# Four MoE layers on one core: running sums of the routing by VectorE scans, rounding in one instruction, other filler run lengths

## The edit

In layer 0 the running sums over 16 experts were made by four shifted adds each, in buffers with a zeroed front; they become one `tensor_tensor_scan` each over all 80 elements, in which the constant `goes_on` (0 at the first expert of a tile, else 1) multiplies the sum so far. A second copy of the comparison `equal` and two memsets of GpSimd go. In layers 0 to 2 the ends of the experts' stretches (`ends`) were a multiplication by a triangular constant and a reduction; they become one scan. In all four layers, adding and subtracting ROUND becomes one instruction. The filler runs around `list_rows` change from 34 and 10 products to 27 and 14 in layer 0, and from 19 to 17 in layer 1. The constants `upto7`, `upto8` and `upto16` go and `goes_on` comes, so the loaded constants are 289 columns narrower.

```diff
@@ -89,9 +89,9 @@
     ("ident", P), ("half", 2), ("minus_half", 2), ("is_patch", TILES), ("is_cls", TILES), ("valid", TILES), ("ones", P), ("before", P), ("headmask", HPT), ("headmask4", 4), ("vmask37", HEADS), ("vmask16", HEADS),
     ("decay", 2 * SEQ), ("sparse", 2 * SEQ), ("causal", 3 * SEQ), ("cos1", SEQ), ("sin1", SEQ), ("cos2", SEQ),
     ("sin2", SEQ), ("pe", TILES * D),
-    ("earlier8", 64), ("earlier7", 49), ("upto7", 49), ("within", P),
-    ("token_no", 2 * TILES), ("slot_no", 4), ("tile_from", 20), ("tile_no", 40), ("spare", 40), ("upto8", 64),
-    ("upto16", 256), ("in_halves", 2 * HCH)])
+    ("earlier8", 64), ("earlier7", 49), ("within", P),
+    ("token_no", 2 * TILES), ("slot_no", 4), ("tile_from", 20), ("tile_no", 40), ("spare", 40),
+    ("goes_on", TILES * L0_E), ("in_halves", 2 * HCH)])
 
 
 FIRST_CONST = CONST_AT["ones"][0]
@@ -164,8 +164,7 @@
     c["tile_from"] = np.tile(np.arange(20, dtype=f)[None] * 32, (P, 1))
     c["tile_no"] = np.tile(np.arange(40, dtype=f)[None], (P, 1))
     c["spare"] = (np.arange(40)[None] * P + i128[:, None]).astype(f)
-    for e in (16, 8, 7):
-        c[f"upto{e}"] = np.tile((np.arange(e)[None] <= np.arange(e)[:, None]).astype(f).reshape(1, -1), (P, 1))
+    c["goes_on"] = np.tile((np.arange(TILES * L0_E) % L0_E > 0).astype(f)[None], (P, 1))
     for e in (8, 7):
         lower = (np.arange(e)[None] < np.arange(e)[:, None]).astype(f)
         c[f"earlier{e}"] = np.tile(lower.reshape(1, -1), (P, 1))
@@ -2281,7 +2280,6 @@
                 pick = sb(f"{tag}_pick", [P, top, TILES, E], where=st)
                 picked = sb(f"{tag}_picked", [P, top, TILES, E], where=st)
                 over = sb(f"{tag}_over", [P, E, steps], where=st)
-                upto = sb(f"{tag}_upto", [P, E, E], where=st)
                 count, ends, starts = (sb(f"{tag}_{n}", [P, E], where=st) for n in ("count", "ends", "starts"))
                 past = sb(f"{tag}_past", [NT, E], where=st)
                 number = sb(f"{tag}_number", [NT, 1], where=st)
@@ -2327,8 +2325,8 @@
                 else:
                     gate_sb = sb(f"{tag}_gate_sb", [P, 2, H], where=st)
                 if many:
-                    wide = TILES * 2 * E
-                    fronts = [w_sb[:, i * wide:(i + 1) * wide].rearrange("p (t e) -> p t e", t=TILES) for i in range(3)]
+                    flat = [w_sb[:, i * TILES * E:(i + 1) * TILES * E] for i in range(4)]
+                    equal, so_far, picks, nth = (f.rearrange("p (t e) -> p t e", t=TILES) for f in flat)
                     best = sb(f"{tag}_best", [P, TILES, 8], where=st)
                     above = sb(f"{tag}_above", [P, TILES, E], where=st)
                     higher = sb(f"{tag}_higher", [P, TILES], where=st)
@@ -2431,9 +2429,6 @@
                     @block.gpsimd
                     def _(pool):
                         pool.memset((chosen[:, TILES, :] if CE == E else chosen[:, :, :]).bitcast(F32), 0.0).then_inc(s_zero, 1)
-                        if many:
-                            for front in fronts[0:2]:
-                                pool.memset(front[:, :, 0:E], 0.0).then_inc(s_zero, 1)
                         if MT * P > H:
                             pool.memset(hid[:, :, H:], 0.0).then_inc(s_pad, 1)
                         pool.wait_ge(s_in, 1)
@@ -2529,9 +2524,9 @@
                         else:
                             stay_awake(pe, 12)
                             count_chosen()
-                            stay_awake(pe, 34 if many else 19)
+                            stay_awake(pe, 27 if many else 17)
                             list_rows()
-                            stay_awake(pe, 10 if many else 22)
+                            stay_awake(pe, 14 if many else 22)
                             turn(0)
                             pe.wait_ge(s_expert, 1)
                         pe.wait_ge(s_all, all_ready)
@@ -2778,36 +2773,26 @@
                                 signal(dve.tensor_scalar(pick[:, i, :, :], rank[:, :, :], float(i), None, ALU.is_equal))
                             wait()
 
-                        def running_sum():
-                            shift, src, dst = 1, fronts[0], fronts[1]
-                            while shift < E:
-                                link(dve.tensor_tensor(dst[:, :, E:], src[:, :, E:], src[:, :, E - shift:2 * E - shift],
-                                                       ALU.add))
-                                shift, src, dst = 2 * shift, dst, src
-                            return src[:, :, E:]
-
                         def by_limit():
                             for t in range(TILES):
                                 signal(dve.max(best[:, t, :], score[:, t, :]))
                             wait()
                             limit = spread(best[:, :, top - 1], "p (t o) -> p t o", [P, TILES, E], o=1)
-                            dve.wait_ge(s_zero, 3)
-                            equal = fronts[2][:, :, E:]
                             signal(dve.tensor_tensor(equal, score, limit, ALU.is_equal))
-                            signal(dve.tensor_tensor(fronts[0][:, :, E:], score, limit, ALU.is_equal))
                             link(dve.tensor_tensor(above[:, :, :], score, limit, ALU.is_gt))
                             signal(dve.tensor_reduce(higher[:, :], above[:, :, :], AX.X, ALU.add))
-                            so_far = running_sum()
+                            link(dve.tensor_tensor_scan(flat[1], const("goes_on"), flat[0], 0.0, ALU.mult, ALU.add))
                             link(dve.tensor_tensor(so_far, so_far, spread(higher[:, :], "p (t o) -> p t o",
                                                                           [P, TILES, E], o=1), ALU.add))
                             link(dve.scalar_tensor_tensor(out=equal, in0=so_far, scalar=float(top), in1=equal,
                                                           op0=ALU.is_le, op1=ALU.mult))
-                            link(dve.tensor_tensor(fronts[0][:, :, E:], above[:, :, :], equal, ALU.add))
-                            link(dve.tensor_tensor(chosen[:, 0:TILES, :], fronts[0][:, :, E:], valid, ALU.mult))
+                            link(dve.tensor_tensor(picks, above[:, :, :], equal, ALU.add))
+                            dve.wait_ge(s_zero, 1)
+                            link(dve.tensor_tensor(chosen[:, 0:TILES, :], picks, valid, ALU.mult))
                             dve.sem_inc(s_chosen, 1)
-                            slot = running_sum()
+                            link(dve.tensor_tensor_scan(flat[3], const("goes_on"), flat[2], 0.0, ALU.mult, ALU.add))
                             wide = [P, top, TILES, E]
-                            link(dve.tensor_tensor(pick[:, :, :, :], spread(slot, "p (a t) e -> p a t e", wide, a=1),
+                            link(dve.tensor_tensor(pick[:, :, :, :], spread(nth, "p (a t) e -> p a t e", wide, a=1),
                                                    spread(const("slot_no")[:, 0:top], "p (i a o) -> p i a o", wide,
                                                           a=1, o=1), ALU.is_equal))
                             link(dve.tensor_tensor(pick[:, :, :, :], pick[:, :, :, :],
@@ -2826,9 +2811,8 @@
                         link(dve.tensor_tensor(over[:, :, :], spread(total, "p (e o) -> p e o", [P, E, steps], o=1),
                                                spread(from_rows, "p (a j) -> p a j", [P, E, steps], a=1), ALU.is_gt))
                         link(dve.tensor_reduce(count[:, :], over[:, :, :], AX.X, ALU.add))
-                        link(dve.tensor_tensor(upto[:, :, :], spread(count[:, :], "p (o f) -> p o f", [P, E, E], o=1),
-                                               const(f"upto{E}").rearrange("p (e f) -> p e f", e=E), ALU.mult))
-                        link(dve.tensor_reduce(ends[:, :], upto[:, :, :], AX.X, ALU.add))
+                        link(dve.tensor_tensor_scan(ends[:, :], const("ones")[:, 0:E], count[:, :], 0.0, ALU.mult,
+                                                    ALU.add))
                         signal(dve.tensor_scalar(past[:, :], ends[0:NT, :], const("spare")[0:NT, 0:1], None, ALU.is_le))
                         link(dve.tensor_tensor(starts[:, :], ends[:, :], count[:, :], ALU.subtract))
                         signal(dve.tensor_reduce(number[:, :], past[:, :], AX.X, ALU.add))
@@ -2843,8 +2827,7 @@
                                                ALU.add))
 
                         link(dve.tensor_scalar(nearest[:, :], at[:, :], 1.0 / P, 0.5 - 0.5 / P, ALU.mult, ALU.subtract))
-                        link(dve.tensor_scalar(nearest[:, :], nearest[:, :], ROUND, None, ALU.add))
-                        link(dve.tensor_scalar(slot_of[:, :], nearest[:, :], ROUND, None, ALU.subtract))
+                        link(dve.tensor_scalar(slot_of[:, :], nearest[:, :], ROUND, ROUND, ALU.add, ALU.subtract))
                         shape = [P, top * TILES, NS]
```

(3 more changed lines are left out.)

## The computation

```python
logits = jnp.einsum('bsh,eh->bse', hidden_states, router_weight) + router_bias   # 16 experts
scores = jax.nn.softmax(logits, axis=-1)
topk_w, topk_i = jax.lax.top_k(scores, 4)
gu = jnp.einsum('bsh,ehn->bsen', hidden_states, gate_up_proj) + gate_up_bias
...
sel = jnp.take_along_axis(down, topk_i[..., None], axis=2)
out = jnp.sum(sel * topk_w[..., None], axis=2)
```

## Baseline

| | before |
|---|---|
| time, median of 3 runs | 703.25 us |
| the profiled execution: its own time, its span | 702.37 us, 700.6 us |
| busy: PE, PEld, DVE, ACT, POOL | 647.6, 479.7, 410.4, 242.0, 274.9 us |
| granted TensorE clock, mean | 0.992 |
| layer 0, 117.8 to 126.6 us: PE, DVE busy; clock | 8.50, 8.18 of 8.80 us; 1.00 |
| layer 0, 129.3 to 134.7 us: PE, DVE busy; clock | 4.13, 3.99 of 5.40 us; 0.68 |
| layer 0, 134.7 to 140.0 us: PE, DVE busy; clock | 4.53, 0.25 of 5.30 us; 0.68 |
| layer 1, 302.0 to 306.0 us: PE, DVE busy; clock | 3.50, 3.90 of 4.00 us; 1.00 |

### One profiled run, no edit

How to read it: one execution, slowest core, us unless ns; L and a number is a source line. 1 busy time by engine, 2 the same in 40 slices (tenths; PEclk the granted TensorE clock), 3 DMA queues, 4 the chain that set the end, 5 groups by cost and what they waited for, 6 DMA issues and landing times. The chain is left out here.

```text
span 700.6 us, 18573 instructions
## 1 busy us (share of the span) xinstructions
PE 647.6 (92%) x7085; PEld 479.7 (68%) x7085; DVE 410.4 (59%) x1066; ACT 242.0 (35%) x576; POOL 274.9 (39%) x313
## 2 busy tenths in 40 slices
PE   7999888899999989989998988889999888999998
PEld 5876788644444868964566776676336667899997
DVE  3839767677766256767815866866782584512211
ACT  2036311155666044134522532324563252111110
POOL 2448801435664121143323826511563381253221
PEclk9999999899999999999999999999999999999999
DMA  9603059734453519766631258002463135587303
GB/s 349 285 1 77 5 212 409 226 111 147 163 158 100 162 46 371 294 229 206 212 98 43 41 212 284 7 3 98 151 220 129 47 38 221 188 285 282 141 21 119
DMA packets 53211, 111.97 MB, mean 160 GB/s; under 512 B 20163, under 2 KB 33668, under 8 KB 50180
## 3 DMA queue, kind: packets, MB, share of 16 engines
q1 hardware_dynamic: 42562, 88.23, 36.5%
q0 software_dynamic: 6144, 15.21, 7.1%
q10 hardware_dynamic: 4418, 7.33, 2.9%
HBM read 96.53 MB, written 14.23 MB: 158 GB/s over the span
## 5 line engine op out<-in xcount | busy, mean ns | idle before, releaser
L287 PE MATMUL ps<-const_sb 128*128 128x128 f32 x988 | 124.6, 282 | 5.0 <-DMA const_sb<-in_consts 4.1
L287 PEld LDWEIGHTS ps<-const_sb 128*128 128x128 f32 x988 | 118.2, 196 | 9.6 <-issue 4.4
L315 POOL TENSOR_TENSOR norm_r<-norm_ve,const_sb 128x2 f32<-128x2 f32 (+1 forms) x24 | 17.5, 730 | 98.1 <-DVE norm_ve L308 78.0
L2563 PE MATMUL ps<-l_room,const_sb 128*64 x104 | 50.3, 607 | 1.4 <-ACT const_sb L2651 1.4
L2563 PE MATMUL ps<-l_w,const_sb 128*32 x132 | 48.8, 506 | 2.7 <-ACT const_sb L2654 0.8
L2563 PE MATMUL ps<-w_sb,const_sb 128*64 128x512 f32 x104 | 50.4, 608 | 0.0
L433 ACT ACTIVATE x_fm<-ps 128x256 f32<-128x256 f32 x35 | 12.2, 382 | 94.6 <-PE ps L406 94.6
L2468 POOL DMA_INDIRECT l0e_y_scratch<-row_sb,l0e_rows_u x26 | 27.6, 1060 | 35.2 <-ACT row_sb L2698 34.8
L2583 PEld LDWEIGHTS ps<-const_sb 128*128 128x128 f32 x117 | 12.2, 142 | 35.7 <-issue 19.0
L2679 ACT ACTIVATE row_sb<-ps 128x256 f32<-128x256 f32 (+1 forms) x53 | 21.4, 404 | 35.4 <-PE ps L2583 35.4
L3159 ACT ACTIVATE l_hid<-ps 128x296 f32<-128x296 f32 x32 | 13.3, 417 | 57.6 <-PE ps L3096 57.6
(11 more groups left out here) (574 smaller groups left out, 1612.4 us busy)
## 6 DMA issues: line engine op xcount, KB each, us to landing
l_w<-in_l_experts SPq DMA_DIRECT2D x1, 8704.0 KB, 26.6
l_room<-in_l_experts SPq DMA_DIRECT2D x1, 8192.0 KB, 23.8
expert_w<-in_l_experts SPq DMA_DIRECT2D x4, 2048.0 KB, 9.2
l_more_w<-in_l_experts SPq DMA_DIRECT2D x4, 2048.0 KB, 9.1
l1e_own_gu<-in_l_experts SPq DMA_DIRECT2D x11, 704.0 KB, 4.5
w_sb<-in_l_biases SPq DMA_DIRECT2D x52, 128.0 KB, 2.9
l_w<-in_l_experts SPq DMA_DIRECT2D x1, 6144.0 KB, 21.6
l2e_own_gu<-in_l_experts SPq DMA_DIRECT2D x11, 512.0 KB, 3.6
```

The lines of the kernel that those rows point to most:

```text
L287: pe.matmul(ps[:, bank, 0:P], ident, ident, start=True, stop=True)
L315: pool.tensor_tensor(r[:, t0:t1], ve[:, t0:t1], power, ALU.pow).then_inc(s_rstd, 1)
L2563: mm = pe.matmul(to[c * R:(c + 1) * R, :], xg_fm[:, r % 2, k, c * R:(c + 1) * R], own_gu[:, c - 1, r % 2, c0:c0 + wide] if c else whole(wh ...
```

## Measured

The edit cost 0.87% of the run time.

The changed kernel takes 708.78 us, median of 6 runs (706.26 to 713.0); the kernel before took 703.47 us in the same comparison (6 runs, 702.17 to 704.79). The ratio is 1.0087, with a 95% interval of 1.0058 to 1.0117: slower, by some 5.3 us. Another comparison later gave 707.86 us against 703.1 us, a ratio of 1.0062 (1.0025 to 1.0099). The profiled execution is the longest of the first six, 713.0 us with a span of 711.1 us, so its trace shows more loss than the median has.

The account below looks back on a forecast made before the run. VectorE was taken to bound the kernel where the change acts. Layer 0's 2.6 us less 0.7, plus 0.5, 0.2 and 0.2 in the other layers, was summed to 2.8 us saved: 700.4 us expected, 698.6 to 702.0.

Parts of the forecast that it names:

- the shortened first run: TensorE's filler products ahead of the list of rows in layer 0: fewer of them should still cover the wait for one-hot rows.
- The saving on VectorE: Layer 0's routing: two running sums save 1.6 us, tile ends 0.6, rounding 0.2, duplicate comparison 0.15; 2.6 us together.
- a scan of 80 elements: Layer 0's running sums: one scan priced like a reduction of 80 elements, 0.24 us, an estimate as no scan was traced.
- the scan for the tile ends: Layer 0: a 0.43 us multiplication and a 0.42 us reduction give way to one short scan, 0.6 us saved.
- That it moves the whole layer: Layer 0: TensorE waits for VectorE's one-hot rows, so a microsecond off the chain ahead of them moves the whole layer.
- 0.7 us were taken off: Layer 0: the earlier first gather meets more of the weight load that runs until about 131 us, so 0.7 us is lost.
- the small gains in the other layers: Layer 1 saves 0.5 us, the third layer's routing 0.2 us, and the last layer's rounding 0.2 us.
- The strongest way to the other side: Layer 0: four more fillers at the lower clock cost 1.6 us, first expert products some 3 us; 704.8 us; slower 0.05.

## Looking back

### Why the prediction was wrong

The forecast was 700.4 us, within 698.6 to 702.0 us and faster with a chance of 0.80; the kernel takes 708.78 us. Two steps failed: the filler lengths were put at nothing, and the microseconds saved on VectorE were taken to move all of layer 0.

**The main cause: the filler products were priced by the time they fill, and not by what their number does to the code behind them.** The prediction said of them that the shortened first run should still cover its wait. It did: the list of rows waited 0.23 us for its one-hot rows after the change, 0.32 us before. The cost lay elsewhere. With the filler lengths of the change and nothing else, the kernel before went from 703.1 to 706.48 us (ratio 1.005, 1.002 to 1.0081). With the scans and as many filler products as before, only split differently, the changed kernel took 704.59 us against 703.06 us before, a loss of 1.5 us instead of 5.

The places of the loss are far from the filler. In ten traces the copy back of layer 0, from its issue to the first sum, took 5.06 to 5.62 us with the old number of filler products and 6.29 to 6.70 us with five fewer, whichever scans, gathers or biases went with it. In layer 3's attention TensorE stopped for 2.2 to 2.5 us in the middle of a row of products in four of six traces with the lower count and in none of four with the old. After it the granted clock was 0.57 in the 6.2 us that followed in the changed kernel, and the attention took 40.0 to 40.9 us instead of 35.8.

The price is not a fixed one. With the bias loads of layer 0 held back until the first gather had landed, the kernel took 701.49 us against 702.2 us before with the lower count (ratio 1.000, 0.9969 to 1.0031), and 702.36 us against 703.06 us with the old one (0.9995, 0.997 to 1.0021): there the five products cost nothing that can be measured. So the loss comes of the lower count together with the rest of the timing, and either putting the count back or holding the biases takes most of it away.

That loads of TensorE's code are at work is a reading, not shown by a wait: it rests on the queue that the profile calls instruction. The page after has this line for it (packets, MB, share of 16 engines):

```profile
q8 instruction: 58, 0.95, 0.6%
```

Its packets are of 16 KB each. In the four traces with the old count one starts 0.6 to 0.7 us after the copy back is first issued, while SyncE and ScalarE are still issuing. Two of the later issues then take 1.1 to 2.0 us instead of 0.5, which would leave the DMA engines more to the first tile. With the lower count it starts 2.2 to 2.5 us after, and all issues take 0.5 us. In layer 3 one starts about half a microsecond before the stop, or with it, and the one ahead of that differs most: it comes 28 us after its predecessor in the four traces with the stop, 21 us in the two with the lower count and no stop, and 15 us in the four with the old count. Why it comes so late in some executions and not in others is open, and no run put five other instructions in the place of the products.

The Trainium skill, Runtime: NRT & Kernel Launch, section Instruction fetch mechanics, says that the code of an engine is refilled by DMA in blocks of 16 KB, and calls the cost of crossing one "mostly hidden". The block size agrees with the 16 KB here; if the stop of 2.20 us is such a crossing, it was not hidden.

**The saving on VectorE was right.** 2.6 us were forecast for layer 0, 2.57 us were measured. Two terms were off by about 0.1 us each and cancel: a scan of 80 elements takes 0.31 to 0.33 us where 0.24 us was assumed, and the scan for the tile ends saved 0.7 us instead of 0.6.

**That it moves the whole layer, and a good part of it would arrive, was wrong.** 0.7 us were taken off because the earlier gather meets a weight load; in truth all of the 2.6 us went, and more. In the changed kernel the first gather was issued 2.46 us sooner and its rows were used 1.33 us later, because no packet of it moved before 132 us. What it met was not so much the weights as the bias loads queued behind them, which kept the DMA engines busy until then. With the bias loads held back until the gather had landed, it took 3.36 us from issue to use instead of 7.92 us. That four gathers then ran together cost the first another 1.15 us, which came back when the later three were made to wait for it. With the scans alone and the old filler lengths the kernel took 703.55 us against 702.2 us: no gain (ratio 1.0015, 0.9997 to 1.0034). Nor did moving the biases bring one: with the biases late the kernel only came back to the time before (ratio 1.000, 0.9969 to 1.0031), as the first sum that needs a bias then came 4.81 us after the first product, instead of 2.56 us where the biases had landed. In that stretch of layer 0 the transfers set the pace, not VectorE.

**Of the small gains in the other layers two came in.** In the eight traces with the scans layer 2 took 0.41 to 0.52 us less from its routing to its first list products (0.2 forecast), and layer 3 0.15 to 0.23 us less to its first gathered rows (0.2 forecast). In layer 1 VectorE's chain is 0.5 us shorter, but the gain at the gathered rows is not shown to be the scans' (0.5 forecast): they came 0.48 us sooner in the changed kernel, 0.54 us sooner with the filler lengths alone and no scan, and 0.58 us later with the scans and the old filler lengths.

**The strongest way to the other side was the clock, and half of it came, by another way.** It had the longer filler run behind the list of rows running at the lower clock, and the first expert products after it; its own terms add up to 705.0 us, not the 704.8 us it names, and the 3 us for the products were read from no row. That run took 3.37 us at the full clock; the clock fell afterwards, in the idle wait for the gather, and stayed at 1.2 GHz into the first products. The change's own share of this is small: with the scans and the old filler lengths the same wait is 5.38 us, and the stretch from the first product to the second bias sum took 7.21 us in both, against 6.59 us before the change. At the full clock throughout, as with the filler lengths alone, it took 5.17 us: the lower clock cost about 2 us there, 1.4 of them before the change too.

### What to carry to other kernels

An earlier request for data is worth only what the DMA queues leave of it: before counting a saving ahead of a gather, look which transfers are in the queues at its new moment, and whether it would have to wait for them in any case. Changing the number of instructions in a long unrolled program, even of products that nobody reads, can cost time in stretches that the change does not touch; change it in a run of its own, and when stretches far from the change differ, put the count back before looking for another reason. What such a change costs is not to be added to other edits as a fixed sum: here it was 3.4 us with the biases loaded early and nothing measurable with them held back.

### What the runs showed that was not expected

Five filler products fewer, ten of 7,085 matmul records, cost 3.4 us of 703; in the traced execution layer 0 was 2.1 us shorter up to its copy back, and the loss lay behind it, mostly in places that the change does not touch. Bias loads that repeat one row over 64 partitions keep the DMA engines as busy as the weight load does while moving about half as much: in the changed kernel 205 to 207 GB/s from 130 to 132 us, after 379 to 395 GB/s from 127 to 129 us, with all 16 engines busy in both.
